# Two scans of a recurrence kernel keep one wait each; their other waits move to the transposes ahead of them

## The chip, the cores and the metric

One core of a Trainium2 chip runs the kernel. The metric is the device time of one execution in microseconds (us); the kernel before took 11134.19 us (median of 3 runs, 11132.61 to 11135.84).

## The reference, cut to what matters

Two sequences of 2048 steps and 512 features pass through four layers, each added to its input. Two of the layers are recurrences, and the change lies in them:

```python
# layer 0, "leaky": one product with the state per step
gate  = sigmoid(h @ Wh.T + z_t @ Wz.T + b)
h_new = tanh(h * (1 - alpha) + gate * z_t)
...
# layer 2, "GRU": three products with the state per step
z  = sigmoid(xzt + h @ U_z + vz)
r  = sigmoid(xrt + h @ U_r + vr)
hh = tanh(xht + r * h @ U + vh)
h_new = (1.0 - z) * h + z * hh
```

Layer 1 between them is a mixture of 16 experts, chosen by a hash of the token, and layer 3 an output product with low-rank adapted weights.

## The kernel before

The sequence is cut into 4 spans of 512 steps. The function `recurrences` runs five times: once the leaky layer alone (span 0), three times the leaky layer of a span together with the GRU of the span before it, and once the GRU alone (span 3). So there are 512 + 3 x 512 + 512 = 2560 steps in time; each layer makes 2048. Between the runs stand the experts (`mixture`), which the change does not touch.

A step follows one order on every engine, written out by hand. In the text a *matvec* is 32 matmuls of TensorE (PE) that multiply the states by one weight matrix. R, Z and H name the GRU's reset gate, update gate and candidate, L the leaky layer. One step of a combined run is:

- PE: the matvecs R and Z as soon as the new GRU state is there, then H as soon as `rh` is there, then L, then eight matmuls that project later inputs (L127).
- VectorE (DVE): transpose `r_t` (L706), product `rh` (L708), transpose `z_t` (L710), the leaky product (L713, which raises `l_leaked`), the kept part of the GRU state (L718, which raises `g_kept`), transpose `h_t` (L720), the GRU's scan (L725, which writes the new state `h_gru`), transpose `l_t` (L728), the leaky scan (L733).
- ScalarE (ACT): sigmoid of r (L594, raises `r_gate`), sigmoid of z (L596), tanh of the candidate (L603, raises `cand`), sigmoid of the leaky gate (L606, raises `l_gate`), tanh of the leaky state (L611).

```python
dve.transpose(th[:], bank[H][p][:, 0:P]).then_inc(pre_h, 1)
if s == 0:
    dve.wait_ge(g_added, i * 2 + p + 1)
dve.wait_ge(g_kept, st + 1)
dve.wait_ge(cand, st + 1)
dve.tensor_tensor_scan(pairs_at(k.h_gru, u + 1), times_g[:], ...
```

Of the kernel before, what the change touches and what calls it, by code (L numbers as in the profile page):

```python
# [11 lines left out]
P = 128  # L12
# [15 lines left out]
R, Z, H, L = range(4)  # L28
# [28 lines left out]
def grouped(t):  # L57
    return t.rearrange("p (c b) -> p c b", b=B)
# [7 lines left out]
def at(ring, n):  # L66

    return ring[:, :, B * n:B * n + B]
# [23 lines left out]
def second(t):  # L92

    return t.rearrange("p (n c e) -> p c n e", c=KC, e=2)[:, :, :, 1]
# [6 lines left out]
def pairs_at(ring, n):  # L101

    return ring[:, 2 * S * n:2 * S * n + 2 * S]
# [301 lines left out]
def recurrences(nc, k, dram, leaky, gru, out=None):  # L405
# [7 lines left out]
    with ExitStack() as ctx:  # L413
# [3 lines left out]
        def sem(n):  # L417
            sems.append(ctx.enter_context(nc.semaphore(n + tag)))
            return sems[-1]
# [3 lines left out]
        bank = [[k.banks[2 * g], k.banks[2 * g + 1]] for g in range(4)]  # L423
        const_in = [sem(f"const_in{g}") if g in gates else None for g in range(4)]
        if with_l:
# [3 lines left out]
            tl = sb("l_t", [P, P])  # L429
            add_l, up = (sb(n, [P, 2 * S]) for n in ("l_gate_and_h", "l_update"))  # L430
            xp_l_in, x_ring_in, l_ps, l_pre, l_gate, l_leaked, l_summed, l_h, l_added = (sem("l_" + n) for n in (
                "xp_in", "x_ring_in", "ps", "pre", "gate", "leaked", "summed", "h", "added"))
        if with_g:
            xp_g = sb("g_x_proj", [P, 2, KC, G * B])
            tz, tr, th = (sb(n, [P, P]) for n in ("z_t", "r_t", "h_t"))
# [3 lines left out]
            xp_g_in, r_ps, z_ps, h_ps, pre_r, pre_z, pre_h, r_gate, z_gate, cand, rh_ready, g_kept, g_h, g_added = (sem("g_" + n) for n in (  # L439
                "xp_in", "r_ps", "z_ps", "h_ps", "pre_r", "pre_z", "pre_h", "r_gate", "z_gate", "cand", "rh_ready", "kept", "h", "added"))  # L440
# [15 lines left out]
        def early_steps(i):  # L456
            return k.A[:, bass.ds(S + i * (OT * S), OT * S)].rearrange("p (t c b) -> p t c b", c=KC, b=B)
# [3 lines left out]
        if outputs:  # L461
            @block.sync
            def _(sp):
                with sp.Fori(0, NI) as n:
                    sp.wait_ge(early_ready, n * KC + KC + 1)
                    sp.dma_start(out[:, bass.ds(n * (OT * S), OT * S)], o_sb[:]).then_inc(early_stored, 16)
                sp.wait_ge(early_stored, 16 * NI + 16)
# [197 lines left out]
        @block.vector  # L665
        def _(dve):
            if outputs:
                dve.sem_inc(early_ready, 1)
                dve.sem_inc(early_stored, 16)
            if adapter:  # L670
                dve.memset(zeros[:], 0.0).then_inc(zeros_made, 1)
                dve.sem_inc(xw_out, 16)
            if with_l:
                dve.wait_ge(k.leaky_in, 16 * 3)
                for b in range(B):
                    dve.tensor_scalar(leak[:, :, b], k.alpha[:], -1.0, 1.0, ALU.mult, ALU.add)
                dve.sem_inc(l_h, 1)
            if with_g:
                dve.memset(times_g[:], 0.0).then_inc(g_h, 1)
            if adapter:  # L680
                dve.memset(k.h_gru[:], 0.0)
                dve.memset(at(k.h_leaky, 0), 0.0)
                dve.tensor_copy(k.before[:, 0:S], k.A[:, 0:S])
                dve.tensor_copy(at(k.h_leaky, U), grouped(k.A[:, 0:S]))
            dve.memset(warm[:], 0.0).then_inc(ready, 1)
            dve.wait_ge(ready, 1)

            def early_output(g):
                i, o = g // KC, g % KC
                if o == 0:  # L690
                    dve.wait_ge(early_stored, 16 * i + 16)
                dve.wait_ge(early_ps, g + 1)
                dve.scalar_tensor_tensor(o_sb[:].rearrange("p (t c b) -> p b t c", c=KC, b=B)[:, :, :, o],
                                         early_steps(i)[:, :, o, :].rearrange("p t b -> p b t"), 2.0,
                                         k.banks[6 + g % 2][:, 0:B * OT].rearrange("p (b t) -> p b t", b=B), ALU.mult, ALU.add).then_inc(early_ready, 1)

            for i in range(NI):
                for u in range(U):
                    st = i * U + u
                    p, s = u // G, u % G  # L700
                    before = u if u else U

                    if with_g:
                        h = second(pairs_at(k.h_gru, before))
                        dve.wait_ge(r_ps, st + 1)
                        dve.transpose(tr[:], bank[R][p][:, 0:P]).then_inc(pre_r, 1)  # L706
                        dve.wait_ge(r_gate, st + 1)
                        dve.tensor_tensor(at(rh, s), gr[:], h, ALU.mult).then_inc(rh_ready, 1)  # L708
                        dve.wait_ge(z_ps, st + 1)
                        dve.transpose(tz[:], bank[Z][p][:, 0:P]).then_inc(pre_z, 1)  # L710
                    if with_l:
                        dve.wait_ge(l_h, st + 1)
                        dve.tensor_tensor(second(add_l[:]), at(k.h_leaky, before), leak[:], ALU.mult).then_inc(l_leaked, 1)  # L713
                    if with_g:
                        if outputs and st and st % (2 * KC) == 0:
                            early_output(st // (2 * KC) - 1)
                        dve.wait_ge(z_gate, st + 1)
                        dve.scalar_tensor_tensor(second(add_g[:]), second(times_g[:]), 1.0, h, ALU.subtract, ALU.mult, reverse0=True).then_inc(g_kept, 1)  # L718
                        dve.wait_ge(h_ps, st + 1)
                        dve.transpose(th[:], bank[H][p][:, 0:P]).then_inc(pre_h, 1)  # L720
                        if s == 0:
                            dve.wait_ge(g_added, i * 2 + p + 1)
                        dve.wait_ge(g_kept, st + 1)
                        dve.wait_ge(cand, st + 1)
                        dve.tensor_tensor_scan(pairs_at(k.h_gru, u + 1), times_g[:], add_g[:], 0.0, ALU.mult, ALU.add).then_inc(g_h, 1)  # L725
                    if with_l:
                        dve.wait_ge(l_ps, st + 1)
                        dve.transpose(tl[:], bank[L][p][:, 0:P]).then_inc(l_pre, 1)  # L728
                        if s == 0:
                            dve.wait_ge(x_ring_in, i * 2 + p + 2)  # L730
                        dve.wait_ge(l_leaked, st + 1)
                        dve.wait_ge(l_gate, st + 1)
                        dve.tensor_tensor_scan(up[:], x_ring[:, p, 2 * S * s:2 * S * s + 2 * S], add_l[:], 0.0, ALU.mult, ALU.add).then_inc(l_summed, 1)  # L733
                    if adapter and u == ADAPT_AT + KC:
                        dve.wait_ge(xw_out, 16 * i + 16)
                        dve.wait_ge(xw_ps, i + 1)
                        dve.tensor_tensor(xw[:], k.banks[0][0:B, :], b2[:], ALU.add).then_inc(xw_ready, 1)
            if outputs:
                early_output(NI * KC - 1)
# [500 lines left out]
```

## Time and profile before

| what | value |
|---|---|
| runs, median (lowest to highest) | 11134.19 us (11132.61 to 11135.84) |
| profiled execution, its own time | 11139.48 us |
| its span in the profile | 11137.6 us |
| PE busy | 10292.5 us (92%) |
| DVE busy | 4723.7 us (42%) |
| ACT busy | 2403.8 us (22%) |
| POOL busy | 312.1 us (3%) |

Busy times are of one profiled execution, as shares of its span. Matmuls overlap in the pipeline, so a high share of PE does not mean that PE works without a pause. The 1.9 us between span and own time lie around the program.

### The profile page before, as it was taken

The page shows a single profiled execution, that of the slowest core. Times are in us where ns is not written, and L with a number is a line of the kernel's source. Part 1 is how long each engine was busy: PE and PEld are TensorE (multiplying, and loading weights), DVE is VectorE, ACT ScalarE, POOL GpSimd, SP SyncE. Part 2 cuts the span into 40 slices and gives each one's busy share as a digit, 9 for nine tenths or more (in the row PEclk, how much of TensorE's full clock was granted, in tenths as well). Part 3 has the DMA queues.
Part 4 walks back from the last instruction along what each step waited for, and adds up shares of the span by engine and source line. Part 5 has one row for each costly group of instructions (what it writes and reads, how often), then busy time and mean ns, then how long its engine had stood idle before and what let it go on. Part 6 is the DMA issues. An engine that isn't in the chain of part 4 may idle for free. (4 is left out here: it accounts for less than half of the span.)

```text
span 11137.6 us, 611378 instructions
## 1 busy us (share of the span) xinstructions
PE 10292.5 (92%) x285193; PEld 8186.0 (73%) x285199; DVE 4723.7 (42%) x19229; ACT 2403.8 (22%) x10971; POOL 312.1 (3%) x739
## 2 busy tenths in 40 slices
PE   6777789999999889999999889999999889999999
PEld 4444448888888558888888468888888457777776
DVE  3333225555555335555555235555555233333333
ACT  1111102222222112222222112222222011111111
POOL 0000000000000000000000000000000000000000
PEclk9999999999999999999999999999999999999999
DMA  2000350000000440000000520000000610000000
GB/s 86 32 25 32 120 210 5 5 5 5 5 5 5 163 160 5 5 5 5 5 5 5 213 110 5 5 5 5 5 5 29 239 64 6 6 6 8 6 6 13
DMA packets 67492, 453.32 MB, mean 41 GB/s; under 512 B 8834, under 2 KB 8834, under 8 KB 39779
## 3 DMA queue, kind: packets, MB, share of 16 engines
q1 hardware_dynamic: 50658, 381.17, 8.7%
q8 instruction: 2213, 36.26, 1.3%
q10 hardware_dynamic: 9216, 16.78, 0.4%
q0 software_dynamic: 5120, 16.78, 0.4%
q14 instruction: 285, 2.33, 0.1%
HBM read 364.30 MB, written 50.40 MB: 37 GB/s over the span
## 5 line engine op out<-in xcount | busy, mean ns | idle before, releaser
L119 PE MATMUL bank<-weights,h_gru 128*2 128x128 f32 x131072 | 4025.2, 274 | 154.2 <-DVE h_gru L725 153.5
L119 PEld LDWEIGHTS bank<-weights,h_gru 128*2 128x2 f32 x131072 | 3458.2, 111 | 567.4 <-DVE h_gru L725 543.4
L119 PE MATMUL bank<-weights,h_leaky 128*2 128x128 f32 (+1 forms) x65536 | 2175.1, 273 | 267.7 <-ACT h_leaky L611 267.6
L119 PE MATMUL bank<-weights,rh_run 128*2 128x128 f32 (+1 forms) x65536 | 2192.1, 274 | 31.1 <-DVE rh_run L708 11.1
L119 PEld LDWEIGHTS bank<-weights,h_leaky 128*2 128x2 f32 (+1 forms) x65536 | 1755.8, 97 | 561.3 <-ACT h_leaky L611 554.1
L119 PEld LDWEIGHTS bank<-weights,rh_run 128*2 128x2 f32 (+1 forms) x65536 | 1611.0, 97 | 576.7 <-DVE rh_run L708 568.5
L706 DVE STREAM_TRANSPOSE r_t_run<-bank 128x128 f32<-128x128 f32 x2048 | 648.4, 317 | 1163.7 <-PE bank L119 1162.6
L720 DVE STREAM_TRANSPOSE h_t_run<-bank 128x128 f32<-128x128 f32 x2048 | 648.3, 317 | 624.9 <-PE bank L119 622.1
L728 DVE STREAM_TRANSPOSE l_t_run<-bank 128x128 f32<-128x128 f32 x2048 | 648.0, 316 | 529.2 <-PE bank L119 508.2
L606 ACT ACTIVATE l_gate_and_h_run<-l_t_run 128x8 f32<-128x8 f32 x2048 | 443.9, 217 | 1798.4 <-DVE l_t_run L728 1798.4
L603 ACT ACTIVATE cand_and_keep_run<-h_t_run 128x8 f32<-128x8 f32 x2048 | 443.4, 216 | 1685.6 <-DVE h_t_run L720 1685.6
L594 ACT ACTIVATE gate_r_run<-r_t_run 128x8 f32<-128x8 f32 x2048 | 428.9, 209 | 1631.4 <-DVE r_t_run L706 1630.3
L710 DVE STREAM_TRANSPOSE z_t_run<-bank 128x128 f32<-128x128 f32 x2048 | 648.0, 316 | 235.6 <-PE bank L119 16.7
L596 ACT ACTIVATE zero_and_z_run<-z_t_run 128x8 f32<-128x8 f32 x2048 | 444.9, 217 | 1373.7 <-DVE z_t_run L710 1373.7
L733 DVE TENSOR_TENSOR_SCAN l_update_run<-l_x_ring_run,l_gate_and_h_run 128x16 f32<-128x16 f32 x2048 | 392.0, 191 | 729.2 <-ACT l_gate_and_h_run L606 728.5
L725 DVE TENSOR_TENSOR_SCAN h_gru<-zero_and_z_run,cand_and_keep_run 128x16 f32<-128x16 f32 x2048 | 391.9, 191 | 726.0 <-ACT cand_and_keep_run L603 726.0
L127 PE MATMUL bank<-weights,g_x_proj_run 128*32 128x128 f32 x12672 | 633.9, 273 | 2.2 <-ACT bank L582 2.2
L708 DVE TENSOR_TENSOR rh_run<-gate_r_run,h_gru 128x8 f32<-128x8 f32 x2048 | 358.4, 175 | 563.6 <-ACT gate_r_run L594 563.6
L611 ACT ACTIVATE h_leaky<-l_update_run 128x8 f32<-128x8 f32 x2048 | 436.0, 213 | 677.1 <-DVE l_update_run L733 677.1
L718 DVE SCALAR_TENSOR_TENSOR cand_and_keep_run<-zero_and_z_run,h_gru 128x8 f32<-128x8 f32 x2048 | 355.6, 174 | 471.4 <-ACT zero_and_z_run L596 466.9
L898 PE MATMUL bank<-weights,xt_run 128*128 128x512 f32 x1024 | 463.4, 606 | 68.9 <-DVE xt_run L941 68.9
L910 PE MATMUL bank<-weights,hidden_run 128*128 128x512 f32 x1024 | 456.6, 599 | 0.0
(159 smaller groups left out, 4127.2 us busy)
## 6 DMA issues: line engine op xcount, KB each, us to landing
weights<-in_w_key SPq DMA_DIRECT2D x64, 2048.0 KB, 8.5
weights<-in_w_value SPq DMA_DIRECT2D x64, 2048.0 KB, 13.2
ada_w_run<-in_w SPq DMA_DIRECT2D x16, 1024.0 KB
xin_run<-expert_in SPq DMA_DIRECT2D x64, 256.0 KB, 13.2
expert_out<-yo_run ACTq DMA_DIRECT2D x64, 256.0 KB, 10.4
weights<-in_wg SPq DMA_DIRECT2D x12, 1024.0 KB, 14.7
weights<-in_ug SPq DMA_DIRECT2D x12, 1024.0 KB, 22.0
acts<-in_x SPq DMA_DIRECT2D x8, 1024.0 KB, 20.0
```

Source lines behind the costliest of these rows:

```text
L119: last = pe.matmul(bank[32 * j:32 * j + m, 0:P], states[:, q, :], w[:, q, j * P:(j + 1) * P], start=False, stop=(q == KC - 1), tile_positi ...
L127: last = pe.matmul(bank[32 * j:32 * j + B * G, 0:P], x[:, q, :], w[:, q, j * P:(j + 1) * P], start=False, stop=(q == KC - 1), tile_positio ...
L596: act.activation(second(times_g[:]), turned(tz, s), ACT.Sigmoid).then_inc(z_gate, 1)
L603: act.activation(first(add_g[:]), turned(th, s), ACT.Tanh).then_inc(cand, 1)
L606: act.activation(first(add_l[:]), turned(tl, s), ACT.Sigmoid).then_inc(l_gate, 1)
L611: act.activation(at(k.h_leaky, u + 1), second(up[:]), ACT.Tanh).then_inc(l_h, 1)
L706: dve.transpose(tr[:], bank[R][p][:, 0:P]).then_inc(pre_r, 1)
L710: dve.transpose(tz[:], bank[Z][p][:, 0:P]).then_inc(pre_z, 1)
L720: dve.transpose(th[:], bank[H][p][:, 0:P]).then_inc(pre_h, 1)
L728: dve.transpose(tl[:], bank[L][p][:, 0:P]).then_inc(l_pre, 1)
L898: last = pe.matmul(k.banks[1 + h][:, :], xt[:, o, :], key[s][:, o, h * 512:(h + 1) * 512], start=(o == 0), stop=(o == KC - 1))
L910: last = pe.matmul(k.banks[5][:, :], hid[:, f, :], val[s][:, f, :], start=(f == 0), stop=(f == FC - 1))
```

## The change

The waits for `g_kept` and `g_added` are asked for ahead of the transpose `h_t` instead of behind it, and those for `l_leaked` and `x_ring_in` ahead of the transpose `l_t`. No instruction that computes is added, removed or moved, and no wait is dropped.

```diff
                         dve.wait_ge(h_ps, st + 1)
-                        dve.transpose(th[:], bank[H][p][:, 0:P]).then_inc(pre_h, 1)
+                        dve.wait_ge(g_kept, st + 1)
                         if s == 0:
                             dve.wait_ge(g_added, i * 2 + p + 1)
-                        dve.wait_ge(g_kept, st + 1)
+                        dve.transpose(th[:], bank[H][p][:, 0:P]).then_inc(pre_h, 1)
                         dve.wait_ge(cand, st + 1)
                         dve.tensor_tensor_scan(pairs_at(k.h_gru, u + 1), times_g[:], add_g[:], 0.0, ALU.mult, ALU.add).then_inc(g_h, 1)
                     if with_l:
                         dve.wait_ge(l_ps, st + 1)
-                        dve.transpose(tl[:], bank[L][p][:, 0:P]).then_inc(l_pre, 1)
+                        dve.wait_ge(l_leaked, st + 1)
                         if s == 0:
                             dve.wait_ge(x_ring_in, i * 2 + p + 2)
-                        dve.wait_ge(l_leaked, st + 1)
+                        dve.transpose(tl[:], bank[L][p][:, 0:P]).then_inc(l_pre, 1)
                         dve.wait_ge(l_gate, st + 1)
                         dve.tensor_tensor_scan(up[:], x_ring[:, p, 2 * S * s:2 * S * s + 2 * S], add_l[:], 0.0, ALU.mult, ALU.add).then_inc(l_summed, 1)
```

The first place is DVE at the start of the leaky layer alone, its first two steps, before the change:

```order
L713 TENSOR_TENSOR l_gate_and_h_run1<-h_leaky,leak_run1 128x4x2 [waits l_h_run1,s_ready_run1]
L728 STREAM_TRANSPOSE l_t_run1<-bank6 128x128 [waits l_ps_run1]
L733 SCALAR_TENSOR_TENSOR l_update_run1<-l_x_ring_run1,l_gate_and_h_run1 128x16 [waits l_gate_run1,l_leaked_run1,l_x_ring_in_run1]
L713 TENSOR_TENSOR l_gate_and_h_run1<-h_leaky,leak_run1 128x4x2 [waits l_h_run1]
L728 STREAM_TRANSPOSE l_t_run1<-bank6 128x128 [waits l_ps_run1]
L733 SCALAR_TENSOR_TENSOR l_update_run1<-l_x_ring_run1,l_gate_and_h_run1 128x16 [waits l_gate_run1,l_leaked_run1]
```

And the same two steps of the leaky layer alone with the change:

```order
L713 TENSOR_TENSOR l_gate_and_h_run1<-h_leaky,leak_run1 128x4x2 [waits l_h_run1,s_ready_run1]
L731 STREAM_TRANSPOSE l_t_run1<-bank6 128x128 [waits l_x_ring_in_run1,l_leaked_run1,l_ps_run1]
L733 SCALAR_TENSOR_TENSOR l_update_run1<-l_x_ring_run1,l_gate_and_h_run1 128x16 [waits l_gate_run1]
L713 TENSOR_TENSOR l_gate_and_h_run1<-h_leaky,leak_run1 128x4x2 [waits l_h_run1]
L731 STREAM_TRANSPOSE l_t_run1<-bank6 128x128 [waits l_leaked_run1,l_ps_run1]
L733 SCALAR_TENSOR_TENSOR l_update_run1<-l_x_ring_run1,l_gate_and_h_run1 128x16 [waits l_gate_run1]
```

The wait instruction has moved from ahead of the scan to ahead of the transpose. Before, it held the wait for `l_gate`; now it holds those for `l_leaked` and `x_ring_in`, and the scan itself carries `l_gate`.

The second place is DVE in a combined run, from the product `rh` of one step to the leaky scan of the same step, before the change:

```order
L708 TENSOR_TENSOR rh_run<-gate_r_run,h_gru 128x4x2 [waits g_r_gate_run5]
L710 STREAM_TRANSPOSE z_t_run<-bank 128x128 [waits g_z_ps_run5]
L713 TENSOR_TENSOR l_gate_and_h_run<-h_leaky,leak_run 128x4x2 [waits l_h_run5]
L718 SCALAR_TENSOR_TENSOR cand_and_keep_run<-zero_and_z_run,h_gru 128x4x2 [waits g_z_gate_run5]
L720 STREAM_TRANSPOSE h_t_run<-bank 128x128 [waits g_h_ps_run5]
L725 SCALAR_TENSOR_TENSOR h_gru<-zero_and_z_run,cand_and_keep_run 128x16 [waits g_cand_run5,g_kept_run5]
L728 STREAM_TRANSPOSE l_t_run<-bank 128x128 [waits l_ps_run5]
L733 SCALAR_TENSOR_TENSOR l_update_run<-l_x_ring_run,l_gate_and_h_run 128x16 [waits l_gate_run5,l_leaked_run5]
```

The same step of a combined run with the change:

```order
L708 TENSOR_TENSOR rh_run<-gate_r_run,h_gru 128x4x2 [waits g_r_gate_run5]
L710 STREAM_TRANSPOSE z_t_run<-bank 128x128 [waits g_z_ps_run5]
L713 TENSOR_TENSOR l_gate_and_h_run<-h_leaky,leak_run 128x4x2 [waits l_h_run5]
L718 SCALAR_TENSOR_TENSOR cand_and_keep_run<-zero_and_z_run,h_gru 128x4x2 [waits g_z_gate_run5]
L723 STREAM_TRANSPOSE h_t_run<-bank 128x128 [waits g_kept_run5,g_h_ps_run5]
L725 SCALAR_TENSOR_TENSOR h_gru<-zero_and_z_run,cand_and_keep_run 128x16 [waits g_cand_run5]
L731 STREAM_TRANSPOSE l_t_run<-bank 128x128 [waits l_leaked_run5,l_ps_run5]
L733 SCALAR_TENSOR_TENSOR l_update_run<-l_x_ring_run,l_gate_and_h_run 128x16 [waits l_gate_run5]
```

Each scan now has one wait, on ACT, as the product `rh` (L708) has before and after. Each transpose has two, of which the one for PE is its own. The GRU-alone run has the same rows without those of the leaky layer.

## Rows read from the trace of the kernel before

**Rows 1.** The page's line of the span.

```profile
span 11137.6 us, 611378 instructions
```

**Rows 2.** By stage: stretch, its us, busy PE, PEld, DVE, ACT, POOL; clock, DMA.

```profile
72.00:1248.00 1176.00, 908.34 (x18848) 548.01 (x18846) 356.62 (x1551) 224.69 (x1055) 35.19 (x95) 1.00 0.09 29
1637.00:3701.00 2064.00, 2053.07 (x69512) 1829.71 (x69502) 1050.74 (x4602) 570.02 (x2685) 56.89 (x157) 1.00 0.02 5
9013.00:11067.00 2054.00, 1897.95 (x53144) 1504.06 (x53142) 777.83 (x3131) 344.33 (x1630) 24.55 (x62) 1.00 0.02 6
```

**Rows 3.** Timeline of one combined step: start us, duration us, instruction, idle before it.

```profile
2606.46 0.19 DVE L725 TENSOR_TENSOR_SCAN h_gru<-zero_and_z_run,cand_and_keep_run 128x16 f32<-128x16 f32 x1 [0.38 <-ACT cand_and_keep_run L603]
...
2608.64 1.06 PE L119 MATMUL bank<-weights,rh_run 128*4 128x128 f32 x32
...
2609.52 1.06 PE L119 MATMUL bank<-weights,h_leaky 128*4 128x128 f32 x32
2609.77 0.32 DVE L720 STREAM_TRANSPOSE h_t_run<-bank 128x128 f32<-128x128 f32 x1 [0.29 <-PE bank L119]
2610.12 0.22 ACT L603 ACTIVATE cand_and_keep_run<-h_t_run 128x8 f32<-128x8 f32 x1 [0.85 <-DVE h_t_run L720]
...
2610.39 0.40 PE L127 MATMUL bank<-weights,g_x_proj_run 128*32 128x128 f32 x8
2610.44 0.19 DVE L725 TENSOR_TENSOR_SCAN h_gru<-zero_and_z_run,cand_and_keep_run 128x16 f32<-128x16 f32 x1 [0.35 <-ACT cand_and_keep_run L603]
...
2610.68 1.50 PE L119 MATMUL bank<-weights,h_gru 128*6 128x128 f32 x48
```

**Rows 4.** Timeline of one step of the leaky layer alone.

```profile
603.38 0.32 DVE L728 STREAM_TRANSPOSE l_t_run<-bank 128x128 f32<-128x128 f32 x1 [0.98 <-PE bank L119]
603.73 0.22 ACT L606 ACTIVATE l_gate_and_h_run<-l_t_run 128x8 f32<-128x8 f32 x1 [1.54 <-DVE l_t_run L728]
604.04 0.19 DVE L733 TENSOR_TENSOR_SCAN l_update_run<-l_x_ring_run,l_gate_and_h_run 128x16 f32<-128x16 f32 x1 [0.35 <-ACT l_gate_and_h_run L606]
...
604.53 0.73 PE L119 MATMUL bank<-weights,h_leaky 128*18 128x128 f32 x19 [0.60 <-ACT h_leaky L611]
```

**Rows 5.** Timeline around the start of a step, GRU alone.

```profile
10302.30 0.59 PE L567 MATMUL bank<-acts,layer 128*128 128x96 f32 x2
...
10303.13 1.65 PEld L119 LDWEIGHTS bank<-weights,h_gru 128*6 128x6 f32 x64 [0.54 <-DVE h_gru L725]
```

**Rows 6.** Groups by line, whole run: count, busy us, mean ns, idle before.

```profile
L603 ACT ACTIVATE cand_and_keep_run<-h_t_run 128x8 f32<-128x8 f32 x2048 | 443.4, 216 | 1685.6 <-DVE h_t_run L720 1685.6
...
L594 ACT ACTIVATE gate_r_run<-r_t_run 128x8 f32<-128x8 f32 x2048 | 428.9, 209 | 1631.4 <-DVE r_t_run L706 1630.3
...
L725 DVE TENSOR_TENSOR_SCAN h_gru<-zero_and_z_run,cand_and_keep_run 128x16 f32<-128x16 f32 x2048 | 391.9, 191 | 726.0 <-ACT cand_and_keep_run L603 726.0
...
L708 DVE TENSOR_TENSOR rh_run<-gate_r_run,h_gru 128x8 f32<-128x8 f32 x2048 | 358.4, 175 | 563.6 <-ACT gate_r_run L594 563.6
```

**Rows 7.** The wait instruction of line 724, whole run: count, duration ns min/median/max.

```profile
L724 DVEq EVENT_SEMAPHORE  x2048: 21/21/50, 1637.0 to 11066.6; - x187
```

**Rows 8.** Groups by line, DVE, leaky layer alone.

```profile
L728 DVE STREAM_TRANSPOSE l_t_run<-bank 128x128 f32<-128x128 f32 x512 | 162.0, 316 | 505.0 <-PE bank L119 505.0
L733 DVE TENSOR_TENSOR_SCAN l_update_run<-l_x_ring_run,l_gate_and_h_run 128x16 f32<-128x16 f32 x512 | 98.0, 191 | 183.2 <-ACT l_gate_and_h_run L606 182.4 <-POOL l_x_ring_run L624 0.8
```

**Rows 9.** Groups by line, ACT, leaky layer alone.

```profile
L606 ACT ACTIVATE l_gate_and_h_run<-l_t_run 128x8 f32<-128x8 f32 x512 | 110.8, 216 | 783.6 <-DVE l_t_run L728 783.6
```

**Rows 10.** Groups by line, DVE, first combined run.

```profile
L706 DVE STREAM_TRANSPOSE r_t_run<-bank 128x128 f32<-128x128 f32 x511 | 161.8, 317 | 169.5 <-PE bank L119 169.2
L720 DVE STREAM_TRANSPOSE h_t_run<-bank 128x128 f32<-128x128 f32 x511 | 161.8, 317 | 155.3 <-PE bank L119 154.0
```

**Rows 11.** Timeline, first and last of 21 long idles before scans.

```profile
109.81 0.19 DVE L733 TENSOR_TENSOR_SCAN l_update_run<-l_x_ring_run,l_gate_and_h_run 128x16 f32<-128x16 f32 x1 [0.75 <-POOL l_x_ring_run L624]
...
10684.96 0.19 DVE L725 TENSOR_TENSOR_SCAN h_gru<-zero_and_z_run,cand_and_keep_run 128x16 f32<-128x16 f32 x1 [0.73 <-ACT cand_and_keep_run L603]
```

## The prediction

> **What bounds the kernel now.** The span is 11137.6 us [rows 1]. The view by stages comes first, because the busy shares of the whole run mix stages with different limits. The leaky layer alone takes 1176 us, a combined run 2064 us and there are three, the GRU alone 2054 us [rows 2]: 1176 + 3 x 2064 + 2054 = 9422 us, or 85% of the span, is recurrence, 512 steps to a stage. TensorE's granted clock is 1.00 in each of these stretches, its upper level of 2.4 GHz, so no term below is about the clock.
>
> Next, the timeline of single steps, to see who waits for whom. In the leaky layer alone everything is one ring: transpose, sigmoid, scan, tanh, matvec, and PE stands idle 0.60 us before it [rows 4]. The reader should see that nothing overlaps the scan there: whatever delays it delays the step. In the GRU alone the ring is R, `rh`, H, transpose, tanh, scan. PE's last other matmuls end at 10302.30 + 0.59 = 10302.89, the next R loads its weights at 10303.13, after 0.54 us of idle on the loading side [rows 5]. The scan is on the path here too.
>
> The combined run needs the closest look, since PE is nearly always busy in it: 2053 of 2064 us [rows 2]. Matmuls overlap, so their pace is read from starts. H starts at 2608.64, L at 2609.52, the projection at 2610.39: 32 matmuls every 0.875 us, or 0.0273 us each. The projection has eight, 0.22 us, so PE could start the next R at 2610.61. It starts at 2610.68, which is 0.05 us after the GRU's scan ended (2610.44 + 0.19) [rows 3]. So the scan still ends last, but by only 0.07 us. The step's length is 2610.44 - 2606.46 = 3.98 us.
>
> Last, the groups by line, for the price of a wait. Idle time of DVE before L708 (one wait, on ACT) and before L725 (two waits, the one on ACT in the wait instruction) both begin at the end of a transpose, and both hold ACT's start, ACT's work and DVE's start. Taking ACT's own time away, over 2048 each: L708 has 563.6 - 428.9 = 134.7 us, 0.066 us each. L725 has 726.0 - 443.4 = 282.6 us, 0.138 us each [rows 6]. The second wait goes with 0.072 us more. The wait instruction is in the trace, 2048 times, with a duration of its own of 21 ns and up to 50 [rows 7]; what follows it has to be started after it. With three waits the idle is 0.38 instead of 0.35 us [rows 3].
>
> **The change, part by part.** *The scans.* Both now carry the late wait themselves, as L708 does, so I price them like L708. The GRU's scan: 282.6 - 134.7 = 147.9 us over its 2048 steps, of which 3/4 = 110.9 in the combined runs and 1/4 = 37.0 in the GRU alone. The leaky scan counts only in the leaky layer alone: idle 183.2 us [rows 8] less ACT's 110.8 us [rows 9] is 72.4 us, less 512 x 0.066 = 33.7 gives 38.7 us. The other 1536 leaky scans are beside the path: in combined runs DVE idles 169.5/511 = 0.33 us before the next `r_t`, waiting for PE [rows 10], so an earlier leaky scan moves nothing there. Sum: 147.9 + 38.7 = 186.6 us.
>
> *Long idles in that sum.* In 21 of the scans on the path (13 of L725, 8 of L733 in the leaky layer alone) the idle is 0.70 to 0.75 us instead of 0.35 [rows 11], 21 x 0.35 = 7.4 us together. They recur at steady distances and may not come from the wait itself. If they stay or move to another instruction, 186.6 becomes 179.2. I take the middle, 183.
>
> *The transposes.* Each gets a wait instruction ahead of it. This costs nothing if the semaphores are raised before PE's matvec ends. For `h_t`, L718 raises `g_kept` and then DVE idles 155.3/511 = 0.30 us for PE before L720 [rows 10]. The trace has no wait instruction ahead of a transpose, so I bound its price: nothing below, 0.072 us above (the row that it is nearest to is the scan's). Both are under 0.30, hence zero on the path. For `l_t` in the leaky layer alone the cover is 505.0/512 = 0.99 us [rows 8]. In combined runs `l_leaked` is raised by L713 before the whole H chain, and a `l_t` late by 0.072 us would use up what the leaky scan gains. The next `r_t` would start when it does now, behind 0.33 us of idle. Without these covers 2560 transposes at 0.072 us would take 184 us, all of the gain.
>
> *What is late next.* In combined runs an R that starts 0.07 us earlier meets the end of PE's own work, computed above as 0.07 us earlier. H after it still waits for `rh`, which moves along with R. The gain just fits; I take off 1 us for steps in which PE itself ran late. So 182 us.
>
> The profiled execution's own time, 11139.5 us, becomes 11139.5 - 182 = 10957.5 us. It lies 5.3 us above the median of the runs, 11134.2, which becomes **10952 us**, 1.6% less.
>
> **The rivals.**
> *PE ends the combined steps.* If the spare of 0.07 us is not real to the last hundredth (pace and starts are read to 0.01 us), PE takes over and part of 110.9 us is lost. With half of it lost the time is 10952 + 55 = 11007 us, with all 11063. For it: PE's busy share. Against it: the scan ends last in every step that I read.
> *The wait instruction is not the cause.* L725 reads more elements than L708 (16 against 8 per partition) and is another operation; the 0.072 us may be its own start. Then nothing changes: 11134 us. Against it: a third wait at the same scan adds 0.03 us [rows 3]. The Trainium skill has a rule on this side. VectorE: DVE Perf Modes, sections The DRAIN you can't avoid and Rules for kernel authors, measured eight chained copies with a semaphore after each against one after the last, found the same time, and advises to count operations, not semaphores. By that the time would stay at 11134. The 0.066 against 0.138 us speak against its use here, where the semaphore comes from another engine.
> *The wait for `g_kept` becomes late*, the rival on the slower side. Between L718 and `h_t` stand 0.30 us. If the wait instruction needed more than that behind L718, H's transpose would start late in 2048 steps; the gain of the GRU's scan is used up when it needs 0.30 + 0.07 = 0.37 us, and each 0.01 us beyond costs 20 us, so at 0.39 us the leaky layer's 38 us are gone too and the kernel becomes slower. At 0.47 us (the 0.40 us by which the longest idle exceeds the usual, plus 0.07) the loss is 0.10 x 2048 = 205 us less 38: 11301 us. Only the 21 long idles show such delays, so this is unlikely.
>
> **How the numbers follow.** A difference under 0.2%, 22 us, counts as no change, about what runs of this kernel can tell. The forecast that all scans on the path gain and the covers hold: 0.79, time 10952, own range 10944 (no long idle left, 186.6, and a few us of the third wait) to 10965. PE ends the combined steps: 0.12, 10965 to 11063. Not the cause: 0.06, 11134. Late `g_kept`: 0.03, above 11157. The range from 10940 to 11007 holds the first case and half of the second, some 0.85. Faster is the first two, 0.91; same 0.06; slower 0.03.
>
> **What would show it.** In the profile after, the idle before L725 and L733 should fall by 0.07 us per scan to about 0.28, the figure of L708. No wait instruction should stand at lines 724 and 732 any more. The idle before `h_t` should stay at 0.30 us, and a GRU-alone step should be shorter by 0.07 us. In a combined step R should start where the projection's eight matmuls end, still a few hundredths after the scan. The forecast is wrong if the idle before the scans stays at 0.35 us, if `h_t` starts later behind H than now, or if combined steps gain less than those of the GRU alone.

## The result, and the profile after the change

The changed kernel takes 10955.15 us (median of 6 runs, 10952.18 to 10958.03), the kernel before beside it 11132.83 us (6 runs). The ratio is 0.984, its 95% interval 0.9827 to 0.9853: 178 us less, where 182 were forecast. The two profiled executions differ by 11139.48 - 10955.1 = 184.4 us in their own time.

The page after has this span, 184.3 us under [rows 1]:

```profile
span 10953.3 us, 611383 instructions
```

The same stages, from the view by stages (stretch, its length, busy time of PE, PEld, DVE, ACT, POOL, clock, DMA), answer to [rows 2]:

```profile
72.00:1211.00 1139.00, 908.81 (x18867) 548.41 (x18856) 357.50 (x1551) 224.85 (x1056) 35.45 (x96) 1.00 0.09 30
1599.00:3625.00 2026.00, 2015.13 (x69544) 1826.51 (x69532) 1054.21 (x4603) 570.38 (x2686) 57.11 (x158) 1.00 0.02 5
8863.00:10883.00 2020.00, 1898.25 (x53152) 1503.82 (x53144) 780.21 (x3132) 344.17 (x1630) 24.91 (x63) 1.00 0.02 6
```

The leaky layer alone went from 1176 to 1139 us, the first combined run from 2064 to 2026, the GRU alone from 2054 to 2020. PE's granted clock is 1.00 as before. The other two combined runs took before, by the same view:

```profile
4092.00:6153.00 2061.00, 2050.39 (x69516) 1826.17 (x69504) 1050.61 (x4602) 569.90 (x2685) 56.85 (x157) 1.00 0.02 5
6546.00:8609.00 2063.00, 2052.03 (x69504) 1826.97 (x69496) 1050.46 (x4602) 569.81 (x2684) 56.89 (x157) 1.00 0.02 5
```

With the change they take 2026 us each (4016 to 6042 and 6435 to 8461). So 37 + 38 + 35 + 37 + 34 = 181 of the 184.3 us lie in the recurrences, and every run has its share.

The groups by line of the whole run (count, busy us, mean ns, idle before) answer to [rows 6]:

```profile
L603 ACT ACTIVATE cand_and_keep_run<-h_t_run 128x8 f32<-128x8 f32 x2048 | 442.9, 216 | 1695.6 <-DVE h_t_run L723 1695.6
...
L594 ACT ACTIVATE gate_r_run<-r_t_run 128x8 f32<-128x8 f32 x2048 | 429.2, 210 | 1598.1 <-DVE r_t_run L706 1598.1
...
L725 DVE TENSOR_TENSOR_SCAN h_gru<-zero_and_z_run,cand_and_keep_run 128x16 f32<-128x16 f32 x2048 | 393.2, 192 | 577.5 <-ACT cand_and_keep_run L603 577.5
...
L708 DVE TENSOR_TENSOR rh_run<-gate_r_run,h_gru 128x8 f32<-128x8 f32 x2048 | 361.2, 176 | 564.0 <-ACT gate_r_run L594 564.0
```

The reader should compare idle less ACT's own time once more. L725 has 577.5 - 442.9 = 134.6 us now, where it had 282.6; L708, which the change does not touch, has 564.0 - 429.2 = 134.8, as before. With one wait the scan costs what the product with one wait costs, 0.066 us.

In the trace of before, line 724 had 2048 wait instructions [rows 7]. Now it has none, and they stand ahead of the transposes, first those of line 720 (ahead of `h_t`), then those of line 728 (ahead of `l_t`); the 128 steps with a third wait have theirs at other lines:

```profile
L720 DVEq EVENT_SEMAPHORE  x1920: 21/21/21, 1602.9 to 10881.4; - x192
```

```profile
L728 DVEq EVENT_SEMAPHORE  x1920: 21/21/21, 73.8 to 8459.4; - x192
```

### The profile page after: what moved, and what is told of

The parts are those of the page before. It is cut to its first block and busy times, and to the rows that moved or that the text cites. A ratio compares the mean times of both kernels' runs of the same rounds, so it can differ in the third digit from the quotient of the medians.

```text
span 10953.3 us, 611383 instructions
## 1 busy us (share of the span) xinstructions
PE 10183.5 (93%) x285198; PEld 8180.6 (75%) x285199; DVE 4736.8 (43%) x19229; ACT 2403.9 (22%) x10971; POOL 313.0 (3%) x739
## 5 line engine op out<-in xcount | busy, mean ns | idle before, releaser
L723 DVE STREAM_TRANSPOSE h_t_run<-bank 128x128 f32<-128x128 f32 x2048 | 649.2, 317 | 632.1 <-PE bank L119 631.2
L731 DVE STREAM_TRANSPOSE l_t_run<-bank 128x128 f32<-128x128 f32 x2048 | 648.9, 317 | 632.5 <-PE bank L119 508.2
L603 ACT ACTIVATE cand_and_keep_run<-h_t_run 128x8 f32<-128x8 f32 x2048 | 442.9, 216 | 1695.6 <-DVE h_t_run L723 1695.6
L594 ACT ACTIVATE gate_r_run<-r_t_run 128x8 f32<-128x8 f32 x2048 | 429.2, 210 | 1598.1 <-DVE r_t_run L706 1598.1
L725 DVE TENSOR_TENSOR_SCAN h_gru<-zero_and_z_run,cand_and_keep_run 128x16 f32<-128x16 f32 x2048 | 393.2, 192 | 577.5 <-ACT cand_and_keep_run L603 577.5
L708 DVE TENSOR_TENSOR rh_run<-gate_r_run,h_gru 128x8 f32<-128x8 f32 x2048 | 361.2, 176 | 564.0 <-ACT gate_r_run L594 564.0
```

The lines of the kernel that those rows point to most:

```text
L603: act.activation(first(add_g[:]), turned(th, s), ACT.Tanh).then_inc(cand, 1)
```

## What the rows after say of each step of the prediction

For the leaky layer alone, the groups of DVE and of ACT answer to [rows 8, 9]:

```profile
L731 DVE STREAM_TRANSPOSE l_t_run<-bank 128x128 f32<-128x128 f32 x512 | 162.3, 317 | 504.5 <-PE bank L119 504.5
L733 DVE TENSOR_TENSOR_SCAN l_update_run<-l_x_ring_run,l_gate_and_h_run 128x16 f32<-128x16 f32 x512 | 98.5, 192 | 144.4 <-ACT l_gate_and_h_run L606 144.4
```

```profile
L606 ACT ACTIVATE l_gate_and_h_run<-l_t_run 128x8 f32<-128x8 f32 x512 | 110.7, 216 | 783.7 <-DVE l_t_run L731 783.7
```

144.4 - 110.7 = 33.7 us where 72.4 were: 38.7 us less, the forecast term. The cover of the wait instruction ahead of `l_t` held: DVE idles 504.5 us for PE there, 505.0 before.

For the first combined run, the groups of DVE answer to [rows 10]:

```profile
L723 DVE STREAM_TRANSPOSE h_t_run<-bank 128x128 f32<-128x128 f32 x512 | 162.3, 317 | 158.5 <-PE bank L119 158.3
...
L706 DVE STREAM_TRANSPOSE r_t_run<-bank 128x128 f32<-128x128 f32 x511 | 162.0, 317 | 169.4 <-PE bank L119 169.4
```

`h_t` still waits 158.5/512 = 0.31 us, and 158.3 of the 158.5 us are put down to PE, so the wait for `g_kept` does not end last. The next `r_t` still waits 0.33 us.

The waits of DVE (who for whom, us in total, times, the longest) show what became of the long idles of [rows 11]. The longest wait before either scan is now 0.3 us, where it was 0.75 us:

```profile
DVE l_update_run L733 <- ACT l_gate_and_h_run L606: 579.2, 2048, 0.3
DVE h_gru L725 <- ACT cand_and_keep_run L603: 577.5, 2048, 0.3
```

None of the 21 long idles is left on the scans. The forecast had taken only half of their 7.4 us as gain.

One combined step of the same shape (H with 128x4 weights, R with 128x6) answers to [rows 3]:

```profile
2549.99 0.19 DVE L725 TENSOR_TENSOR_SCAN h_gru<-zero_and_z_run,cand_and_keep_run 128x16 f32<-128x16 f32 x1 [0.28 <-ACT cand_and_keep_run L603]
...
2552.17 1.06 PE L119 MATMUL bank<-weights,rh_run 128*4 128x128 f32 x32
...
2553.05 1.06 PE L119 MATMUL bank<-weights,h_leaky 128*4 128x128 f32 x32
2553.30 0.32 DVE L723 STREAM_TRANSPOSE h_t_run<-bank 128x128 f32<-128x128 f32 x1 [0.29 <-PE bank L119]
2553.65 0.22 ACT L603 ACTIVATE cand_and_keep_run<-h_t_run 128x8 f32<-128x8 f32 x1 [0.85 <-DVE h_t_run L723]
...
2553.90 0.19 DVE L725 TENSOR_TENSOR_SCAN h_gru<-zero_and_z_run,cand_and_keep_run 128x16 f32<-128x16 f32 x1 [0.28 <-ACT cand_and_keep_run L603]
2553.92 0.40 PE L127 MATMUL bank<-weights,g_x_proj_run 128*32 128x128 f32 x8
...
2554.14 1.06 PE L119 MATMUL bank<-weights,h_gru 128*6 128x128 f32 x32
```

It takes 2553.90 - 2549.99 = 3.91 us, where it took 3.98. The projection starts at 2553.92, its eight matmuls end their issue 0.22 us later, at 2554.14, and R starts at 2554.14. It is also 0.05 us after the scan's end (2553.90 + 0.19), as before. In this step the 0.07 us to spare are used up to the hundredth, and R still follows the scan.

In the GRU alone, PE's loading side idles 0.47 us before R instead of the 0.54 of [rows 5]:

```profile
9503.74 1.65 PEld L119 LDWEIGHTS bank<-weights,h_gru 128*8 128x8 f32 x64 [0.47 <-DVE h_gru L725]
```

## The experiments

Four theories are told apart. Theory A: only the place of the late wait counts; a wait that ends last costs 0.07 us more when it stands in a wait instruction by itself, and a wait that ends early costs nothing there. Theory B: the number of waits at the scan counts, whichever is last. Theory D: in combined steps the change uses up what TensorE has to spare. Theory E: those steps are far from TensorE's own limit.

**Same place, other order.** The waits stay at the scans, but the late one is named first.

```diff
                         dve.transpose(th[:], bank[H][p][:, 0:P]).then_inc(pre_h, 1)
+                        dve.wait_ge(cand, st + 1)
                         if s == 0:
                             dve.wait_ge(g_added, i * 2 + p + 1)
                         dve.wait_ge(g_kept, st + 1)
-                        dve.wait_ge(cand, st + 1)
...
                         dve.transpose(tl[:], bank[L][p][:, 0:P]).then_inc(l_pre, 1)
+                        dve.wait_ge(l_gate, st + 1)
                         if s == 0:
                             dve.wait_ge(x_ring_in, i * 2 + p + 2)
                         dve.wait_ge(l_leaked, st + 1)
-                        dve.wait_ge(l_gate, st + 1)
```

> The waits stay at the scans as in the kernel before, but the late one (for the tanh or the sigmoid) is named first, so the scan carries it and the wait instruction ahead of the scan holds the early ones. Theory A (place: only a late wait in a wait instruction of its own is dear, 0.072 us): the same gain as the change, 10955 us, between 10945 and 10965; idle before both scans about 0.28 us. Theory B (number: a scan with two waits is dear, whichever holds the late one): no gain, 11133 us, idle 0.35 us.

Measured: 10969.0 us, 0.9847 of the kernel before (0.9834 to 0.9861), 170 us less. The groups by line of DVE show why:

```profile
L733 DVE TENSOR_TENSOR_SCAN l_update_run<-l_x_ring_run,l_gate_and_h_run 128x16 f32<-128x16 f32 x2048 | 393.7, 192 | 578.8 <-ACT l_gate_and_h_run L606 578.8
L725 DVE TENSOR_TENSOR_SCAN h_gru<-zero_and_z_run,cand_and_keep_run 128x16 f32<-128x16 f32 x2048 | 392.8, 192 | 577.4 <-ACT cand_and_keep_run L603 577.4
```

The scans have as many waits as before the change (line 724 has 2048 wait instructions, as in [rows 7]), and idle 577.4 and 578.8 us, as little as with it. Theory B falls: what counted is which wait the instruction itself carries. The time is 4 us above the stated bounds, on a chip where the kernel before took 11138.9 instead of 11132.8 us. The gain of 170 us is 8 us under that of the change; the intervals of the two ratios overlap.

**Same number, the late wait apart at the transposes.** The changed kernel with the names turned round there.

```diff
-                        dve.wait_ge(h_ps, st + 1)
                         dve.wait_ge(g_kept, st + 1)
                         if s == 0:
                             dve.wait_ge(g_added, i * 2 + p + 1)
+                        dve.wait_ge(h_ps, st + 1)
                         dve.transpose(th[:], bank[H][p][:, 0:P]).then_inc(pre_h, 1)
...
-                        dve.wait_ge(l_ps, st + 1)
                         dve.wait_ge(l_leaked, st + 1)
                         if s == 0:
                             dve.wait_ge(x_ring_in, i * 2 + p + 2)
+                        dve.wait_ge(l_ps, st + 1)
                         dve.transpose(tl[:], bank[L][p][:, 0:P]).then_inc(l_pre, 1)
```

> The changed kernel with the order of the names at the two transposes turned round: the wait instruction now holds the late wait for TensorE's matvec, and the transpose carries the early one. The scans keep their single wait. Theory A: each transpose on the path starts 0.072 us later, 2560 of them, +184 us: about 11139 us, between 11115 and 11150, back at the kernel before. Theory B (only the scan's number of waits counts): 10955 us as with the change.

Measured: 11146.78 us, 1.0006 of the kernel before (0.9997 to 1.0015). The whole gain is gone. The groups by line of DVE:

```profile
L723 DVE STREAM_TRANSPOSE h_t_run<-bank 128x128 f32<-128x128 f32 x2048 | 649.1, 317 | 785.7 <-PE bank L119 785.5
L731 DVE STREAM_TRANSPOSE l_t_run<-bank 128x128 f32<-128x128 f32 x2048 | 648.9, 317 | 671.2 <-PE bank L119 548.3
...
L725 DVE TENSOR_TENSOR_SCAN h_gru<-zero_and_z_run,cand_and_keep_run 128x16 f32<-128x16 f32 x2048 | 393.0, 192 | 578.8 <-ACT cand_and_keep_run L603 578.8
```

The scan kept its gain (578.8 us of idle). But `h_t` idles 785.7 us where the changed kernel's L723 has 632.1 (from its groups by line): 153.6/2048 = 0.075 us each, lost one step earlier in the same ring. Long idles, too, stand there now: in the GRU alone six of the `h_t` idle 0.72 us where the others idle 0.38, in two series 648 us apart, and in the changed kernel none does. Theory A forecast the time to 8 us.

**Each half alone.** First the GRU's half of the diff, the leaky half as before.

> Of the change only the half for the GRU's scan and the transpose h_t. Forecast of the sum: 147.9 us of gain (110.9 in the three combined runs, 37.0 in the GRU alone): 10985 us; if TensorE ended the combined steps and cut their gain by half, 11040 us; if the leaky half carried the gain of the combined runs, 11096 us.

Measured: 10998.75 us, 0.9875 (0.986 to 0.989), 140 us less than the kernel before on that chip, where 147.9 were forecast. By stages (columns as above; leaky alone, first combined run, GRU alone):

```profile
72.00:1250.00 1178.00, 908.99 (x18864) 548.54 (x18853) 357.31 (x1551) 224.96 (x1056) 35.33 (x96) 1.00 0.09 29
1638.00:3663.00 2025.00, 2018.20 (x69496) 1829.32 (x69487) 1049.32 (x4601) 570.23 (x2684) 57.07 (x157) 1.00 0.02 5
8906.00:10926.00 2020.00, 1898.57 (x53156) 1505.30 (x53148) 779.70 (x3132) 344.36 (x1630) 24.72 (x63) 1.00 0.02 6
```

The combined run lost 39 us and the GRU alone 34; the leaky layer alone has its old length to 2 us. Then the leaky half, the GRU's half as before.

> Of the change only the half for the leaky scan and the transpose l_t. Forecast of the sum: 38.7 us of gain, all in the leaky layer alone: 11094 us, and combined steps as long as before. If the leaky scan counted in combined runs too, 4 x 38 = 152 us: 10981 us.

Measured: 11111.98 us, 0.9975 (0.9966 to 0.9985), 27 us less. By stages, with all three combined runs:

```profile
72.00:1212.00 1140.00, 909.55 (x18884) 549.10 (x18874) 357.06 (x1551) 224.91 (x1056) 35.24 (x95) 1.00 0.09 30
1601.00:3666.00 2065.00, 2050.32 (x69515) 1827.47 (x69504) 1052.84 (x4602) 569.91 (x2684) 56.77 (x157) 1.00 0.02 5
4059.00:6124.00 2065.00, 2049.62 (x69496) 1826.79 (x69488) 1052.64 (x4601) 570.20 (x2685) 56.91 (x158) 1.00 0.02 5
6516.00:8582.00 2066.00, 2050.80 (x69528) 1827.91 (x69516) 1053.05 (x4603) 570.33 (x2686) 56.79 (x158) 1.00 0.02 5
8987.00:11042.00 2055.00, 1898.26 (x53144) 1505.38 (x53144) 779.60 (x3132) 344.47 (x1630) 24.66 (x63) 1.00 0.02 6
```

The leaky layer alone lost 36 us, near its term. The combined runs did not gain: 2065 + 2065 + 2066 us, where the three of before took 2064, 2061 and 2063 us. So the leaky scan is off the path there, as forecast, but 8 us are lost. They have a row: the product `rh` (L708), which is on the path, was busy 358.4 us before [rows 6] and is busy 12.4 us more here. In the GRU alone it lasts 0.170 us in both kernels, so all of it lies in the combined runs.

```profile
L708 DVE TENSOR_TENSOR rh_run<-gate_r_run,h_gru 128x8 f32<-128x8 f32 x2048 | 370.8, 181 | 563.5 <-ACT gate_r_run L594 563.5
```

Most of these products last 0.17 us as ever; 84 last 0.40 to 0.48 us, where 37 were over 0.33 us before. In each of the 84, GpSimd's add for a later layer (L634) runs beside it, as in this stretch of the timeline:

```profile
2309.95 0.48 POOL L634 TENSOR_TENSOR acts<-acts,h_gru 128x128 f32 x1
2309.99 0.47 DVE L708 TENSOR_TENSOR rh_run<-gate_r_run,h_gru 128x8 f32<-128x8 f32 x1 [0.28 <-ACT gate_r_run L594]
```

With the half alone the two meet more often. That GpSimd's add is what lengthens the product was not tried.

The halves together give 140 + 27 = 167 us, some 11 short of the whole 178. The intervals of the halves, 0.15% and 0.1% (17 and 11 us), allow that, so nothing is read from it.

**TensorE's spare time.** Into both kernels goes one more projection per combined step, of zeros, so it takes time and adds nothing to the sums.

```diff
+                        if both:
+                            project(pe, bank[g][1 - p], w_in[g], nil, 0)
                         project(pe, bank[g][1 - p], w_in[g], inputs(g, 1 - p), q)
```

> The kernel before with one projection more in each combined step (of zeros, so the sums stay as they are): eight matmuls in the profile's count, 0.218 us of TensorE. Theory D (TensorE has 0.07 us to spare in a combined step before, none after the change): the step grows by 0.218 - 0.073 = 0.145 us, 1536 steps, +223 us: 11356 us. Theory E (the combined steps hang on the scan alone, far from TensorE's own limit): +0 to 20 us, about 11140 us.

> The changed kernel with the same projection of zeros more in each combined step. Theory D (0.005 us to spare after the change): +0.213 us x 1536 = +327 us: 11282 us, only 74 us under the kernel before with the same extra work, since the gain of the combined runs is lost to TensorE and that of the two other stages stays (38 + 35 us). Theory E: the gain of the change stays whole, 178 us under the kernel before with the extra work.

Measured: 11367.33 us for the kernel before with it (+227, ratio 1.0202, 1.0185 to 1.0219) and 11285.58 us for the changed one (ratio 1.0128 to the kernel before, 1.0111 to 1.0145). Theory D forecast 11356 and 11282. By stages, the first combined run and the GRU alone, before with more work and after with more work:

```profile
1639.00:3774.00 2135.00, 2123.37 (x73632) 1974.06 (x73620) 1051.20 (x4602) 569.53 (x2684) 56.89 (x157) 1.00 0.02 5
9242.00:11298.00 2056.00, 1898.33 (x53144) 1505.20 (x53143) 779.00 (x3132) 344.45 (x1630) 24.54 (x62) 1.00 0.02 6
```

```profile
1601.00:3736.00 2135.00, 2123.89 (x73648) 1972.40 (x73640) 1051.70 (x4604) 570.05 (x2685) 56.99 (x157) 1.00 0.02 5
9197.00:11215.00 2018.00, 1898.13 (x53144) 1503.69 (x53144) 778.88 (x3130) 344.27 (x1630) 24.51 (x62) 1.00 0.02 6
```

The combined runs are now equally long, 2135 us, with the change or without. The GRU alone still shows 38 us between the two. The kernels differ by 82 us, near D's 74 and far from E's 178. A combined step grew by 71/512 = 0.139 us before the change and by 109/512 = 0.213 us with it, for 0.218 us of work: 0.08 us were to spare before, 0.005 are with it. When TensorE ends the step, the scans' 0.07 us are worth nothing there.

**A mixed version**, the GRU's half as in the change and the leaky half with the late wait named first at the scan, beside the changed kernel on one chip.

> The changed kernel itself, for comparison on the same chip as the three kernels beside it: 0.984 of the kernel before, about 178 us less, idle before both scans 0.28 us.

> The GRU's half as in the change; the leaky half keeps its waits at the scan, with the late one named first. The wait instruction no longer stands between the GRU's scan and the transpose l_t, so l_t follows the scan 0.014 us after its end as before the change, not 0.082. Theory A: l_t and the leaky scan are off the path in combined runs, so the time is that of the change within 0.2%. If the 0.068 us at l_t counted: 1536 x 0.068 = 104 us faster than the change.

Measured: 10962.94 us for the change (0.9846, 0.9833 to 0.9859) and 10962.97 us for the mixed version (0.9846, 0.9833 to 0.986). They are the same, as theory A said. One point of the expectation was wrong. The timeline of DVE in the mixed version:

```profile
2561.16 0.32 DVE L723 STREAM_TRANSPOSE h_t_run<-bank 128x128 f32<-128x128 f32 x1 [0.30 <-PE bank L119]
2561.76 0.19 DVE L725 TENSOR_TENSOR_SCAN h_gru<-zero_and_z_run,cand_and_keep_run 128x16 f32<-128x16 f32 x1 [0.28 <-ACT cand_and_keep_run L603]
2562.03 0.32 DVE L728 STREAM_TRANSPOSE l_t_run<-bank 128x128 f32<-128x128 f32 x1
```

There is no wait instruction ahead of `l_t`, and it still starts 2562.03 - 2561.95 = 0.08 us behind the scan, not 0.014. So the wait instruction did not delay it in the change, where it idles as long (632.5 us less the leaky layer's 504.5, over 1536: 0.08 us). It starts 0.87 us after `h_t`, and matvec L starts 0.875 us after H [rows 3]: `l_t` waits for TensorE, before and after, and an earlier scan only leaves a longer gap ahead of it.

**The same late wait apart on two other engines.** In the changed kernel an early, long satisfied wait is named first, at ScalarE's tanh of the candidate and, in another kernel, at TensorE's matvec H.

```diff
+                        act.wait_ge(pre_z, st + 1)
                         act.wait_ge(pre_h, st + 1)
...
+                        pe.wait_ge(g_h, st + 1)
                         pe.wait_ge(rh_ready, st + 1)
```

> The changed kernel with one more wait at ScalarE's tanh of the candidate: an early one, long satisfied, is named first, so the late wait for the transpose h_t stands in a wait instruction of its own. If the price of that holds on ScalarE as on VectorE (0.072 us): 2048 x 0.072 = +147 us on the changed kernel. If it is VectorE's alone: no change.

Measured: 11094.08 us (0.9963, 0.9949 to 0.9976), 131 us above the changed kernel beside it. The group of the tanh, a line lower in this kernel:

```profile
L604 ACT ACTIVATE cand_and_keep_run<-h_t_run 128x8 f32<-128x8 f32 x2048 | 443.7, 217 | 1833.2 <-DVE h_t_run L724 1833.2
```

Its idle is 1833.2 us, 1695.6 for L603 in the changed kernel above: 137.6/2048 = 0.067 us each. The price holds on ScalarE.

> The changed kernel with one more wait at TensorE's matvec H: an early one, long satisfied, is named first, so the late wait for rh stands in a wait instruction of its own. H is on the path in 2048 steps. If the price holds on TensorE too (0.072 us): +147 us on the changed kernel. If TensorE pays nothing: no change.

Measured: 11350.0 us (1.0191, 1.0177 to 1.0205), 387 us above the changed kernel, not 147. By stages, first combined run and GRU alone, the changed kernel on that chip and then this one:

```profile
1601.00:3630.00 2029.00, 2014.72 (x69440) 1825.76 (x69432) 1053.48 (x4598) 569.46 (x2682) 57.42 (x157) 1.00 0.02 5
8867.00:10887.00 2020.00, 1899.13 (x53195) 1505.43 (x53191) 780.78 (x3132) 344.17 (x1630) 24.60 (x62) 1.00 0.02 6
```

```profile
1601.00:3747.00 2146.00, 2051.04 (x69510) 1862.27 (x69504) 1053.72 (x4600) 569.45 (x2683) 57.18 (x157) 1.00 0.02 4
9218.00:11280.00 2062.00, 1898.43 (x53156) 1519.72 (x53148) 780.17 (x3132) 344.51 (x1630) 24.67 (x62) 1.00 0.02 6
```

In the GRU alone it is 42/512 = 0.082 us a step, near the price. In a combined run it is 117/512 = 0.23 us. The weight loads of R and Z, which both read `h_gru`, and of H (idle before, and what ended it), the changed kernel and then this one:

```profile
L119 PEld LDWEIGHTS bank<-weights,h_gru 128*2 128x2 f32 x131072 | 3457.9, 111 | 423.0 <-DVE h_gru L725 270.6 <-issue 5.7
...
L119 PEld LDWEIGHTS bank<-weights,rh_run 128*2 128x2 f32 (+1 forms) x65536 | 1609.3, 97 | 580.6 <-DVE rh_run L708 573.1 <-issue 0.3
```

```profile
L119 PEld LDWEIGHTS bank<-weights,h_gru 128*2 128x2 f32 x131072 | 3502.1, 111 | 644.4 <-DVE h_gru L726 265.9 <-issue 242.5
...
L119 PEld LDWEIGHTS bank<-weights,rh_run 128*2 128x2 f32 (+1 forms) x65536 | 1703.7, 97 | 629.9 <-issue 614.5
```

The loads of R and Z now idle 242.5 us for "issue", 5.7 before: time in which the engine waited for nothing that the profile shows, in other matvecs than the one with the extra wait. The expectation missed this second cost, and its cause is open.

## Why the prediction was right, and where it was not

- *The price of a late wait in its own instruction, 0.072 us.* Shown as a price of the arrangement: it goes from the scans when the instruction carries the late wait, in two arrangements, and comes back when a transpose's late wait is set apart.
- *The terms.* Leaky layer alone 38.7 us forecast, 37 by its stage. Combined runs 110.9 less 1 forecast, 38 + 35 + 37 = 110 by their stages. GRU alone 37.0 forecast, 34 by its stage. Stages are read to 1 us at either end.
- *The long idles.* Mis-sized: I had counted half of 7.4 us, and none is left on the scans. With the late wait named first at the scans there is none either; each half alone clears its own scan and leaves them at the other; and with a late wait apart at the transposes there are some at `h_t`. So they come with the late wait instruction; why only some of these have one is open.
- *The covers of the transposes.* Held: 0.31 us ahead of `h_t`, 0.99 us ahead of `l_t`. The bound of 0.072 us for a wait instruction ahead of a transpose, if its wait were the late one, came out at 0.075.
- *TensorE's spare 0.07 us.* Right to about a hundredth: the kernels with more work give 0.08 us before the change and 0.005 with it. That it just fits was luck as much as reckoning: times read to 0.01 us could not have told 0.06 from 0.08.
- *What `l_t` waits for.* Missed: I let a late wait instruction delay it in combined runs. It waits for matvec L. It is off the path, so the time did not depend on it.
- *Against the medians* the forecast of 10952 is 3 us off. The profiled execution of before ran 6.65 us above the median of the kernel before, and the gain of the profiled pair is 184.4 us where 182 were forecast.

## What to carry to other kernels

In a ring of small instructions each wrong order cost 0.07 us per step on VectorE and ScalarE; at VectorE's two scans that was 1.6% here, with no arithmetic changed. Before counting such a gain, work out from starts how much the next engine has to spare.

## What the runs showed of the hardware that was not expected

A late wait set apart on TensorE cost 0.082 us a step in the GRU alone, where TensorE has idle time, and 0.23 us in a combined run, where it is busy for 2015 of 2029 us, with 242.5 us of idle for issue at the matvecs R and Z, ahead of which no wait was set apart. Why these pay is open. And 21 idles of 0.35 us extra before VectorE's scans went away together with the late wait instructions, at equal counts of instructions that compute. The product `rh` of 0.17 us lasted 0.40 to 0.48 us in the 84 steps of one run in which GpSimd's L634 ran beside it that long.
